# Key operands' constant rows copied by ScalarE, keys stored per batch, and a new order of the steps

## What was changed

The step `const` moves from GpSimd, which cleared each slot and ran five selects on it, to ScalarE, which copies the same pattern out of the identity in five activations; GpSimd clears only the unused columns between the two halves, once, for both slots. The store of the keys is cut in six transfers a layer, two for batch 0 and four for the others, with a semaphore each group; `k_dram` holds the first 128 columns a second time behind the others, so that a unit's keys come in six transfers where there were nine. The turning of Wv and Wo becomes a part of its own, W0_V, and their loads have their own semaphore. ScalarE's loads are issued in another order. The list of steps is new from end to end; its start is shown here.

```diff
--- before.py
+++ after.py
@@ -95,11 +95,11 @@
 
 
 
-W0_T, CTX_T, K0, V0, COLS, W1_T, ROWS, JOINED, JOINED_BIAS, K1, V1 = range(1, 12)
-CASTS, UPS = 0, 12
+W0_T, CTX_T, K0, W0_V, V0, COLS, W1_T, ROWS, JOINED, JOINED_BIAS, K1, V1 = range(1, 13)
+CASTS, UPS = 0, 13
 
 MOVED = (V0, W1_T, ROWS, V1)
-PARTS = dict(CASTS=CASTS, W0_T=W0_T, CTX_T=CTX_T, K0=K0, V0=V0, COLS=COLS, W1_T=W1_T, ROWS=ROWS, JOINED=JOINED,
+PARTS = dict(CASTS=CASTS, W0_T=W0_T, CTX_T=CTX_T, K0=K0, W0_V=W0_V, V0=V0, COLS=COLS, W1_T=W1_T, ROWS=ROWS, JOINED=JOINED,
              JOINED_BIAS=JOINED_BIAS, K1=K1, V1=V1, UPS=UPS)
 
 
@@ -114,81 +114,82 @@
-load.a0.0 ln.a0.0 load.a0.1 setup.a0.W0_T setup.a0.CTX_T ln_hat.a0.0 mask.a0.0 setup.a0.K0 load.a0.2 setup.a0.V0
-mask_T.a0.0 setup.a0.CASTS setup.a0.COLS xhat_T.a0.0 setup.a0.W1_T setup.a0.ROWS setup.a0.JOINED keys.a0.0
-load.a0.3 query.a0.0 peak.a0.0 peak.a0.1 peak.a0.2 peak.a0.3 peak.a0.4 peak.a0.5 peak.a0.6 peak.a0.7 peak.a0.8
-peak.a0.9 peak.a0.10 peak.a0.11 q_top.a0.0 q_copy.a0.0 peak.a0.12 peak.a0.13 peak.a0.14 peak.a0.15 q_top.a0.1
-q_top.a0.2 mask.a1.0 load.a0.4 setup.a0.JOINED_BIAS setup.a0.UPS values.a0.0 q_top.a0.3 const.a0.0 const.a0.1
-q_max.a0.0 q_max.a0.1 q_max.a0.2 q_max.a0.3 peak_T.a0.0 keys.a1.0 mask_T.a1.0 ln.a1.0 setup.a0.K1 values.a1.0
-scores.a0.0 scores.a0.1 q_copy.a1.0 scores.a0.2 scores.a0.3 scores.a0.4 ln_hat.a1.0 setup.a0.V1 weigh.a0.0
-sums.a0.0 xhat_T.a1.0 scores.a0.5 scores.a0.6 scores.a0.7 sums_T.a0.0 query.a1.0 q_top.a1.0 q_top.a1.1
-scores.a0.8 cast0.m0.0 cast0.m0.1 attn_bias.a1.0 peak.a1.0 q_top.a1.2 peak.a1.1 peak.a1.2 attn_bias.a0.0
-peak.a1.3 peak.a1.4 q_top.a1.3 scores.a0.9 peak.a1.5 peak.a1.6 peak.a1.7 load.a0.5 load.a0.6 peak.a1.8 peak.a1.9
-peak.a1.10 peak.a1.11 peak.a1.12 peak.a1.13 weigh.a0.1 cast0.m0.2 cast0.m0.3 sums.a0.1 peak.a1.14 peak.a1.15
-sums_T.a0.1 peak_T.a1.0 q_max.a1.0 q_max.a1.1 values.b0.0 heads_T.a0.0 scores.a1.0 q_max.a1.2 q_max.a1.3
-scores.a1.1 attn_out.a0.0 ln.m0.0 scores.a1.2 scores.a1.3 scores.a1.4 scores.a1.5 scores.a1.6 weigh.a1.0
-ln_hat.m0.0 scores.a1.7 load.a0.7 scores.a1.8 scores.a1.9 cast1.f0.0 xhat_T.m0.0 sums.a1.0 sums.a1.1 cast1.f0.1
...
+load.a0.0 mask.a0.0 load.a0.1 setup.a0.W0_T setup.a0.CTX_T ln.a0.0 mask_T.a0.0 const.a0.0 load.a0.2 load.a0.3
+setup.a0.K0 const.a0.1 setup.a0.W0_V setup.a0.V0 keys.a0.0 setup.a0.CASTS setup.a0.COLS setup.a0.W1_T
+ln_hat.a0.0 ln.a1.0 mask.a1.0 xhat_T.a0.0 ln_hat.a1.0 values.a0.0 mask_T.a1.0 query.a0.0 values.a1.0 keys.a1.0
+xhat_T.a1.0 setup.a0.ROWS setup.a0.JOINED peak.a0.0 peak.a0.1 peak.a0.2 peak.a0.3 peak.a0.4 peak.a0.5
+q_copy.a0.0 peak.a0.6 q_top.a0.0 q_top.a0.1 peak.a0.7 q_top.a0.2 peak.a0.8 peak.a0.9 peak.a0.10 attn_bias.a0.0
+q_top.a0.3 load.a0.4 peak.a0.11 peak.a0.12 peak.a0.13 peak.a0.14 peak.a0.15 query.a1.0 setup.a0.JOINED_BIAS
+q_top.a1.0 q_top.a1.1 q_top.a1.2 peak.a1.0 peak.a1.1 peak.a1.2 q_copy.a1.0 q_max.a0.0 peak_T.a0.0 peak.a1.3
+peak.a1.4 peak.a1.5 q_max.a0.1 q_max.a0.2 q_max.a0.3 peak.a1.6 scores.a0.0 scores.a0.1 scores.a0.2 q_top.a1.3
+peak.a1.7 scores.a0.3 scores.a0.4 peak.a1.8 peak.a1.9 peak.a1.10 peak.a1.11 setup.a0.UPS scores.a0.5 peak.a1.12
+scores.a0.6 scores.a0.7 sums.a0.0 attn_bias.a1.0 peak.a1.13 peak.a1.14 peak.a1.15 weigh.a0.0 scores.a0.8
+scores.a0.9 peak_T.a1.0 setup.a0.K1 sums_T.a0.0 q_max.a1.0 q_max.a1.1 q_max.a1.2 q_max.a1.3 cast0.m0.0 sums.a0.1
+weigh.a0.1 scores.a1.0 scores.a1.1 scores.a1.2 sums_T.a0.1 scores.a1.3 scores.a1.4 heads_T.a0.0 scores.a1.5
+scores.a1.6 cast0.m0.1 attn_out.a0.0 weigh.a1.0 ln.m0.0 sums.a1.0 scores.a1.7 scores.a1.8 scores.a1.9
+ln_hat.m0.0 sums_T.a1.0 weigh.a1.1 sums.a1.1 xhat_T.m0.0 setup.a0.V1 up0.m0.0 sums_T.a1.1 up0.m0.1 cast0.m0.2
+cast0.m0.3 up0.m0.2 up0.m0.3 load.a0.5 heads_T.a1.0 gate.m0.0 route.m0.0 up0.m0.4 cast0.m0.4 down0.m0.0
+attn_out.a1.0 ln.m1.0 load.a0.6 load.a0.7 load.a0.8 load.a0.9 load.a0.10 mask.b0.0 up0.m0.5 up0.m0.6 up0.m0.7
+keys.b0.0 mask.b1.0 cast0.m0.5 cast0.m0.6 cast0.m0.7 cast1.f0.0 cast1.f0.1 cast1.f0.2 ln_hat.m1.0 down0.m0.1
+down0.m0.2 down0.m0.3 mask_T.b0.0 up0.m0.8 up0.m0.9 up0.m0.10 cast1.f0.3 up0.m0.11 up0.m0.12 ln.a2.0 mask.a3.0
+xhat_T.m1.0 up0.m0.13 down0.m0.4 up0.m0.14 up0.m0.15 down0.m0.5 down0.m0.6 down0.m0.7 mask_T.b1.0 up0.m1.0
+up0.m1.1 up0.m1.2 ln.b0.0 gate.m1.0 up0.m1.3 ln_hat.b0.0 route.m1.0 up0.m1.4 up0.m1.5 down0.m1.0 down0.m1.1
...
@@ -232,7 +233,9 @@
          "down1": "down1_done"}
 
 
-MOVES = {"keys_moved": ("keys", 3 * 3), "q_lo_moved": ("query", QUADS), "q_hi_moved": ("q_copy", 1),
+STORES = (2, 4)
+
+MOVES = {"keys_moved": ("keys", 3 * 2), "q_lo_moved": ("query", QUADS), "q_hi_moved": ("q_copy", 1),
          "mask_moved": ("mask_T", 1)}
 
 
@@ -359,22 +362,22 @@
         up0_f = hnorm[:, 0].rearrange("p a c -> p (a c)")
         up1_f = hnorm[:, 1].rearrange("p a c -> p (a c)")[:, 0:E1 * FF1]
 
-        k_dram = nc.dram_tensor("k_dram", (2, P, 2, B, PW), F32, kind="Internal").ap()
+        k_dram = nc.dram_tensor("k_dram", (2, P, 2, B, PW + MAIN), F32, kind="Internal").ap()
 
         ps = ctx.enter_context(nc.psum_tensor("ps", [P, 8, 512], F32))
-        ld_rows, ld_flat, ld_w, ld_w1, ld_head, ld_ctx = (
-            sem(n) for n in ("ld_rows", "ld_flat", "ld_w", "ld_w1", "ld_head", "ld_ctx"))
+        ld_rows, ld_flat, ld_w, ld_wv, ld_w1, ld_head, ld_ctx = (
+            sem(n) for n in ("ld_rows", "ld_flat", "ld_w", "ld_wv", "ld_w1", "ld_head", "ld_ctx"))
         ld_gate, ld_up0, ld_dn0, ld_dn1, ld_up1 = (sem(n) for n in ("ld_gate", "ld_up0", "ld_dn0", "ld_dn1", "ld_up1"))
         ld_wo1 = sem("ld_wo1")
         ld_x = [sem(f"ld_x{b}") for b in range(B)]
         ld_mask = [[sem(f"ld_mask{layer}_{b}") for b in range(B)] for layer in range(2)]
         stored = sem("stored")
-        IDENT, CONST = 4, 8
+        IDENT, CONST = 6, 8
         dens_made, gate0_made = sem("dens_made"), sem("gate0_made")
         ident_made, const_made, const_cast = sem("ident_made"), sem("const_made"), sem("const_cast")
         setup_full, setup_free, setup_dve = sem("setup_full"), sem("setup_free"), sem("setup_dve")
-        setup_moved, operand_zero = sem("setup_moved"), sem("operand_zero")
-        k_stored = [sem(f"k_stored{layer}") for layer in range(2)]
+        setup_moved = sem("setup_moved")
+        k_stored = [[sem(f"k_stored{layer}_{i}") for i in range(2)] for layer in range(2)]
 
         def wait_part(eng, part):
 
@@ -506,7 +509,8 @@
             last = hid_at.before((u, e))
             if last is None:
                 for layer in range(2):
-                    eng.wait_ge(k_stored[layer], 16)
+                    for i in range(2):
+                        eng.wait_ge(k_stored[layer][i], 16 * STORES[i])
                 return
             if last[0].kind == "moe0":
                 wait(eng, "down0_full", *last)
@@ -543,7 +547,7 @@
 
             sp.dma_start(w_nat[:, 0], a["L0_xattn_Wq"]).then_inc(ld_w, 16)
             load_x(0)
-            sp.dma_start(w_nat[:, 3], a["L0_xattn_Wo"]).then_inc(ld_w, 16)
+            sp.dma_start(w_nat[:, 3], a["L0_xattn_Wo"]).then_inc(ld_wv, 16)
 
             def load(n):
                 if n == 0:
@@ -599,8 +603,13 @@
                 elif kind == "setup" and arg in (K0, K1):
                     layer = int(arg == K1)
                     wait_part(sp, arg)
-                    sp.dma_start(k_dram[layer].rearrange("p t b k -> p t (b k)"), k_nat[:])\
-                      .then_inc(k_stored[layer], 16)
+                    own = k_nat[:].rearrange("p t (b k) -> p t b k", b=B)
+                    for at, n in ((0, PW), (PW, MAIN)):
+                        sp.dma_start(k_dram[layer, :, :, 0, at:at + n], own[:, :, 0, 0:n]).then_inc(k_stored[layer][0], 16)
+                    for part in range(2):
+                        for at, n in ((0, PW), (PW, MAIN)):
+                            sp.dma_start(k_dram[layer, :, part, 1:B, at:at + n], own[:, part, 1:B, 0:n])\
+                              .then_inc(k_stored[layer][1], 16)
                 elif kind == "mask_T":
                     i = m_at.slot(u)
                     wait(sp, "mask_T_free", u, 0)
@@ -610,15 +619,15 @@
                 elif kind == "keys":
                     i, last = k_at.slot(u), k_at.before(u)
                     wait(sp, "operand_made", NAMES["a0"], i)
-                    sp.wait_ge(k_stored[u.layer], 16)
+                    sp.wait_ge(k_stored[u.layer][int(u.b > 0)], 16 * STORES[int(u.b > 0)])
                     if last:
                         wait(sp, "scores_full", last, 2 * NCH - 1)
                     n = 2 * HD
                     for to, row, part in ((k_top, 0, 0), (k_low, 0, 0), (k_low, QD, 1)):
                         from_k = k_dram[u.layer, :, part, u.b].rearrange("(q c d) k -> c d q k", q=QUADS, c=2)
-                        for c, at, keys in ((0, 0, slice(0, PW)), (1, PB, slice(MAIN, PW)), (1, MAIN + 64, slice(0, MAIN))):
-                            sp.dma_start(to[row + c * n:row + (c + 1) * n, i, :, at:at + keys.stop - keys.start]
```

(112 more changed lines are left out.)

30 lines of the change are left out of this document (added).

## The computation

```python
x = x + L0_xattn(layernorm(x), ctx, ctx, mask, Wq, Wk, Wv, Wo, bo)   # softmax(mask(q k^T) / sqrt(128)) v, then Wo
x = x + L0_ffn(layernorm(x), gate_w, w1, w2)                         # 8 experts, top 2
x = x + L1_xattn(layernorm(x), ctx, ctx, mask, Wq, bq, ..., Wo, bo)  # two projections a side, with biases
x = x + L1_ffn(layernorm(x), router_w, ...)                          # 4 experts, top 2, then a layer norm
...
k = (keys @ Wk.T).reshape(N, Klen, HEADS, HEAD_DIM)                  # keys = ctx, 77 rows a batch
energy = jnp.where(mask == 0, -1e20, jnp.einsum('nqhd,nkhd->nhqk', q, k))
```

## Baseline

| | before |
|---|---|
| median of 3 runs | 381.78 us (381.46 to 387.19) |
| the profiled execution's own time | 379.87 us |
| its span in the profile | 377.8 us |
| mean granted TensorE clock | 0.961 |
| TensorE (PE) busy | 335.4 us, 89% |
| weight loads (PEld) busy | 271.8 us, 72% |
| VectorE (DVE) busy | 271.2 us, 72% |
| ScalarE (ACT) busy | 248.8 us, 66% |
| GpSimd (POOL) busy | 101.2 us, 27% |

### Its profile

How to read it: one execution, slowest core, us unless ns; L and a number is a source line. 1 busy time by engine, 2 the same in 40 slices (tenths; PEclk the granted TensorE clock), 3 DMA queues, 4 the chain that set the end, 5 groups by cost and what they waited for, 6 DMA issues and landing times.

```text
span 377.8 us, 7018 instructions
## 1 busy us (share of the span) xinstructions
PE 335.4 (89%) x2130; PEld 271.8 (72%) x2130; DVE 271.2 (72%) x1068; ACT 248.8 (66%) x484; POOL 101.2 (27%) x110
## 2 busy tenths in 40 slices
PE   1547989999999998999999999999999989969990
PEld 1426656597999975758676999899899647657890
DVE  3966756438587745978878999529787475799985
ACT  1340776875768697887886676753876758466771
POOL 2999214213022010022224531101200101453411
PEclk9855899999999999999999999999999999999996
...
DMA packets 30011, 19.77 MB, mean 52 GB/s; under 512 B 14371, under 2 KB 25463, under 8 KB 29719
## 3 DMA queue, kind: packets, MB, share of 16 engines
...
## 4 chain that ended last, share of the span: by engine, by line
PE 71%; DVE 10%; ACT 5%; issue 5%; POOL 4%; DMA 2%; SPq 1%; POOLq 0%; ACTq 0%; DVEq 0%
PE ps L1411 12%; PE ps L1229 8%; PE ps L1438 6%; PE ps L1362 6%; PE ps L1361 6%; PE ps L1233 5%; PE ps L1235 5%; PE ps L1234 5%; PE ps L1374 4%; PE ps L1372 4%; PE ps L1340 4%; PE ps L1393 2%; DVE neg_max L1119 2%; POOL k_low L680 1%; DVE hbn L1170 1%
## 5 line engine op out<-in xcount | busy, mean ns | idle before, releaser
L1411 PEld LDWEIGHTS ps<-dn,hid_T 128*128 128x128 f32 x512 | 59.7, 192 | 1.3 <-DVE x L1137 0.3
L1411 PE MATMUL ps<-dn,hid_T 128*128 128x128 f32 x512 | 60.5, 275 | 0.0
L1119 DVE TENSOR_REDUCE neg_max<-ps 128x4 f32<-128x308 f32 x128 | 51.8, 468 | 9.5 <-PE ps L1340 9.2
L855 ACT ACTIVATE hid_T<-ps 128x512 f32<-128x512 f32 x64 | 36.4, 596 | 29.2 <-PE ps L1411 18.9
L711 POOL TENSOR_TENSOR rstd<-var_e,neg_half 128x4 f32<-128x4 f32 x16 | 16.2, 1013 | 140.8 <-DVE var_e L1069 140.8
L832 ACT ACTIVATE prob<-ps 128x512 f32<-128x512 f32 x80 | 43.0, 602 | 4.7 <-PE ps L1362 2.4
L1161 DVE SCALAR_TENSOR_TENSOR x<-ps,comb,x 128x128 f32<-128x128 f32 x128 | 36.0, 343 | 12.5 <-PE ps L1411 11.6
L1361 PE MATMUL ps<-m_top,k_top 109*128 109x512 f32 x96 | 40.3, 420 | 0.0
L1340 PE MATMUL ps<-k_top,m_top 109*128 109x308 f32 x128 | 30.6, 355 | 9.8 <-DMA k_low<-k_dram 6.2
L1362 PE MATMUL ps<-m_low,k_low 80*128 80x512 f32 x96 | 38.0, 396 | 0.0
L1340 PEld LDWEIGHTS ps<-k_top,m_top 109*128 109x128 f32 x128 | 22.5, 206 | 16.3 <-issue 11.1
...
## 6 DMA issues: line engine op xcount, KB each, us to landing
...
```

Source lines behind the costliest of these rows:

```text
L855: s.activation(hid_T[:, hid_at.slot((u, e)), half], ps[:, bank_of(kind, u, arg), :], ACT.Silu).then_inc(sems["silu_done"], 1)
L1119: v.tensor_reduce(neg_max[:, max_at.slot(u), t, quad * QH:(quad + 1) * QH] .rearrange("p (c h) -> p c h", h=2), ps[:, bank_of(kind, u, arg ...
L1411: ins = m(ps[:, to, t * P:(t + 1) * P], hid_T[:, h, half, t * P:(t + 1) * P], dn0[:, arg, half], start=(half == 0), stop=(half == 1))
```

## Expected

TensorE was taken to set the pace after the start, so only its idle time could be won: the first peak matmul about 4.5 us sooner, small effects after it, net 4.3 us; 381.8 - 4.3 = 377.5 us, range 371.5 to 383.5.

## Timing with the edit

New time over old: 0.963, so faster.

The changed kernel took 368.47 us (median of 4 runs, 368.07 to 371.6), the kernel before 384.28 us beside it (median of 4, 381.46 to 387.19). The ratio is 0.963, with a 95% interval of 0.952 to 0.974: faster by 3.7%. Ratios here leave out executions in a second, slower state, which the medians contain; one of 386.79 us still counts in this one, and without it the kernel before averages 381.62 us against 369.15 us, a ratio of 0.967.

What follows compares the result with a forecast made beforehand.

Steps and rivals of the forecast that it cites:

- most likely within 2%: Whole kernel: chance 0.69 of a time within 2%, 0.22 of faster and 0.09 of slower by over 2%.
- TensorE is the limit after the start, and GpSimd's constants held the first peak matmul: TensorE busy all 40 us between 100 and 140 us; before, GpSimd's constants until 25.47 us delay keys to 30.96 us.
- the gain can only be idle time of TensorE: The change can win only where TensorE idles, mainly before the first peak matmul.
- when the first peak matmul starts: At the start: layer norm and query end near 26.5 us, the first peak matmul starting about 4.5 us sooner.
- the query as what ends last: Before the first peak matmul: the query, no longer the keys, ends last, behind the second batch's layer norm.
- 3.3 us were estimated: On ScalarE at the start: five copies of 2,464 columns for one slot take some 3.3 us, 6.6 us for both.
- From there TensorE has the same work: After the first peak matmul: TensorE's work is unchanged; net gain of 4.3 us from a start 4.5 us sooner.
- an idle microsecond won and one lost: After the start: the second batch, ready earlier, may fill an idle microsecond; ScalarE's 6.6 us more may cost one.
- the new order as a risk alone: Later stages, above all the last 38 us: new waits could double 11.4 us idle, giving 389 us; slower chance 0.09.
- The size of the stores: Key stores and transfers at the start: six stores for one cost 2.1 us of issue, six transfers for nine save 1.2 us.

Runs made afterwards that it cites:

- a kernel with the same code and order up to there: Changed kernel's code and new order up to m1's layer norm (about 75 us), then the remaining steps in the old order; 378.58 us, ratio 0.995.

## Looking back

### Why the prediction was wrong

Forecast were 377.5 us (371.5 to 383.5), a gain of 4.3 us, and most likely within 2%; measured 368.5 us, a ratio of 0.963.

**The main cause of the gain** is the move of the key operands' constants off GpSimd, together with an order that uses the freed start. TensorE's work stayed the same, 335.4 and 335.8 us, and its idle time fell from 42.4 to 30.2 us, 9.7 us of that before 80 us. With the constants alone put back on GpSimd the kernel took 383.6 us, 15.1 us more than the changed one took in another session. With the whole new code but the old order it took 378.7 us, a ratio of 0.991; with the old code and the new order 390.5 us, a ratio of 1.021. Neither half has the gain: about 3.4 us from the code, a loss of about 8 us from the order, and 13 to 14 us (0.033 to 0.037 of 381 us) from both. TensorE's idle time before 80 us tells the same: 22.3 us before, 17.1 us with the new code and the old order, 31.2 us with the old code and the new order, 12.6 us with both.

**Right: TensorE is the limit after the start, and GpSimd's constants held the first peak matmul.** Said was that the gain can only be idle time of TensorE. It was, to within 0.4 us.

**Right, with some luck: when the first peak matmul starts.** Said was 26.5 us, 4.5 us sooner, with the query as what ends last. Measured were 26.67 us, 4.4 us sooner, at the end of a chain of layer norm, projection and copies. The last link was not the query itself: its copy on ScalarE was done at 24.1 us, and the Copy of the bias rows, which stands behind two matmuls that took 1.06 us, at 26.0 us. In a kernel with the same code and order up to there those two matmuls took 2.00 us, as at the lower clock, and the first peak matmul came at 27.91 us; so some 1.2 us of the 4.4 are the clock of that execution. Other details were off without harm: one slot's constants took 2.71 us on ScalarE where 3.3 us were estimated; and batch 1's x was issued at 15.8 us and there at 18.6 us, so what held the query's copy on ScalarE was that batch's layer norm and mask rather than its load.

**Wrong: "From there TensorE has the same work", with an idle microsecond won and one lost.** This step equated the gain with the shift of one matmul. The work is the same only in total. In the new order 58 matmuls stand before the first peak where 42 stood, 3.4 us more of work, because the values of batches 0 and 1 and the turning of batch 1's mask and normalised x (16 matmuls) were brought forward into time in which TensorE waited anyway. So idle time before the first peak fell by 7.8 us and not by 4.4. Another 2.0 us went between there and 80 us, where both kernels with the new code and the old start still had 2.3 us of it; 0.3 us went in the middle, and 2.2 us at the end, by what was not traced. The shift was right; the term for what the order does behind and around it was put at nothing and measured 7.8 us of idle time (12.2 less 4.4), which is more than the forecast gain.

**Wrong: the new order as a risk alone.** It had been taken as the way to the slower side. With the new code and the old start, the new order of the later stages took the kernel from 378.7 to 374.9 us, and the new start from there to 368.5 us. How the former 3.8 us come about is not settled: those two kernels' profiles differ by only 1.5 us in idle time (36.9 and 35.4 us), and the rest was not traced.

**The size of the stores.** Six stores for one were counted as 2.1 us of issue more, against 1.2 us saved by shorter transfers. They cost more than that (1.29 and 2.63 us where one store took 0.50, so 3.4 us more), and the transfers save 1.1 us. Yet nothing was lost by it: with one store SyncE waited 3.5 us for it to land, so that batch 0's key transfers were issued from 21.0 us on in both kernels. What differed is that everything behind them in SyncE's order, batch 1's keys above all, moves up (the last of these issued at 31.7 us and at 34.2 us). With one store and nine transfers put back the kernel took 373.1 us. Its first peak matmul came 1.6 us later, but only 0.4 us later than in the kernel whose two bias matmuls also took 2.00 us (27.91 us), and its idle time is 0.9 us more, none of it before 80 us. So the sign of this term was wrong, and its size is small in idle time and otherwise open.

GpSimd's slowness at this work was bigger than a look at its share suggests. Five selects took 11.1 us for 2,464 columns, 4.5 ns a column; ScalarE's five copies of the same columns took 2.71 us, 1.1 ns a column. The Trainium skill, "GPSIMD Engine Reference", section 4.1, calls one-input elementwise work there roughly line-rate, in a row on add, multiply and max that does not name the select with a pattern; that select took four times as long a column here as ScalarE's Copy, so the row can't be carried over to it.
